# Fold matrices loaded ahead of the tokens, the weight products in earlier slots, and the second pass from slot 20

## What was changed

The eight `wt` row blocks are loaded and centred before slot 0, `a1` comes in eight pieces, and the first x tiles are asked for after the sixth to eighth weight sums. Four of the eight row blocks of the first product (eight PSUM banks) are accumulated as the pieces come (`q_early`). The other four go in slots 0 to 7, the second product goes in slots 8 to 15, and `wo` is staged from slot 5 for centring in slots 8 to 15. K tiles are prepared one slot further ahead (`turn_tile`, `norm_tile`) and run in slots 0 to 31 without a gap, so 12 of them instead of 8 lie in the second pass. B0 is 20 instead of 24, and SLOTS is 55 instead of 59. The kv pieces of the first sequence take three slots instead of four. The Q steps 12 to 31 have one slot each, from the fifth slot of the second pass on. The denominator of the first block comes one slot earlier and its scaling three slots earlier.

```diff
-B0 = 24
+B0 = 20
-FIRST_Q = 8
-FIRST_P = 16
+EARLY_Q = 4
+FIRST_P = 8
...
 def k_tile(T):
-    if 0 <= T < B0 + 4:
-        return T
-    return T - 2 if B0 + 6 <= T < B0 + 10 else None
+    return T if 0 <= T < NG else None
+def turn_tile(T):
+    if T < NT - 1:
+        return T + 1
+    return k_tile(T) if T >= NT else None
+def norm_tile(T):
+    if T < NT - 1:
+        return T + 2
+    return k_tile(T + 1) if T >= NT else None
 def q_at(T):
     s = T - B0
-    if 11 <= T < 23:
-        return [T - 11]
-    if s in (4, 5):
-        return [2 * s + 4, 2 * s + 5]
-    return [s + 8] if 8 <= s < 24 else []
+    if 8 <= T < B0:
+        return [T - 8]
+    return [s + 8] if 4 <= s < 24 else []
...
 # SyncE
             def load_first():
+                for n in range(3):
+                    stage(n)
                 e.dma_start(out=eye_f[:], in_=eye_d).then_inc(s_w["eye"], 16)
-                e.dma_start(out=xb_b[0][:], in_=wk_d).then_inc(s_xb[0], 16)
+                for n in range(3, NCH):
+                    stage(n)
+                e.wait_ge(g_w, NCH - 2)
+                e.dma_start(out=xb_b[NCH % 3][:], in_=wk_d).then_inc(s_xb[NCH % 3], 16)
...
 # GpSimd
-            big("a1", big_a1, a1_d)
+            for k in range(NCH):
+                e.dma_start(out=chunk(big_a1, k, D), in_=a1_d[rows(k), :]).then_inc(s_a1[k], 16)
...
+            for n in range(NCH):
+                centre(n)
             norm1(0)
+            norm1(1)
...
 # TensorE
+            def q_early():
+                for k in range(NCH):
+                    e.wait_ge(s_a1[k], 16)
+                    e.wait_ge(g_w, k + 1)
+                    for i, ps in enumerate((PS_A, PS_K, PS_G, PS_H)):
+                        for h in range(2):
+                            r = mm(ps[:, h * 512:(h + 1) * 512],
+                                   chunk(big_a1, k, D)[:, i * 128:(i + 1) * 128],
+                                   chunk(big_wt, k, D)[:, h * 512:(h + 1) * 512],
+                                   k == 0, k == NCH - 1)
+                            if k == NCH - 1:
+                                r.then_inc(p_qp, 1)
...
+            q_early()
             e.wait_ge(v_w, 2)
-            for T in range(SLOTS):
+            t1(0)
+            for T in range(NT):
+                k_feat(T)
+                if T + 1 < NT:
+                    t1(T + 1)
+                if T < FIRST_P:
+                    if T:
+                        gram(T - 1)
+                    q_half(EARLY_Q + T // 2, T % 2)
+                else:
+                    p_half(T - FIRST_P, 0)
+                    q_step(q_at(T)[0])
+                    gram(T - 1)
+                    p_half(T - FIRST_P, 1)
+            for T in range(NT, SLOTS):
...
 # ScalarE
+            for n in range(NCH):
+                weight_sums(n)
+                if n >= NCH - 3:
+                    load_a(n - NCH + 3)
+            for i in range(EARLY_Q):
+                q_out(i)
+            cache(0)
+            load_a(3)
+            for T in range(NT):
+                phi_k(T)
+                if T + 1 < NT:
+                    cache(T + 1)
+                load_a(T + 4)
+                if T >= NCH:
+                    phi_q(q_at(T)[0])
+                    weight_sums(T)
```

More of the change, by code:

```diff
@@ L24, with wt_index @@
 XW = NCH * XC
-B0 = 24
+B0 = 20
 SLOTS = B0 + NG + 3
-FIRST_Q = 8
-FIRST_P = 16
+EARLY_Q = 4
+FIRST_P = 8
 NSTAGE = 2 * NCH
 def k_tile(T):
-    if 0 <= T < B0 + 4:
-        return T
-    return T - 2 if B0 + 6 <= T < B0 + 10 else None
+    return T if 0 <= T < NG else None
[7 more added lines that the diff above has]
+    return k_tile(T + 1) if T >= NT else None
 def q_at(T):
     s = T - B0
-    if 11 <= T < 23:
-        return [T - 11]
-    if s in (4, 5):
-        return [2 * s + 4, 2 * s + 5]
-    return [s + 8] if 8 <= s < 24 else []
+    if 8 <= T < B0:
+        return [T - 8]
+    return [s + 8] if 4 <= s < 24 else []
 def den_at(T):
     s = T - B0
-    if T == 17:
+    if T == NT:
         return 0
-    return s // 4 + 1 if s % 4 == 0 and 0 <= s <= 24 else None
+    if s == 13:
+        return 4
+    return s // 4 + 1 if s % 4 == 0 and 0 <= s <= 24 and s != 12 else None
 def scale_at(T):
     s = T - B0
-    if T in (21, 22):
-        return 0, T - 21
-    return (s // 4 + 1, s % 4 - 2) if 0 <= s < 28 and s % 4 >= 2 else None
+    if T in (18, 19):
+        return 0, [T - 18]
+    if s in (14, 15):
+        return 4, [[], [1, 0]][s - 14]
+    return (s // 4 + 1, [s % 4 - 2]) if 0 <= s < 28 and s % 4 >= 2 else (None, [])
 def kv_at(T):
     s = T - B0
[L68 to L71, removed]
+    seq, step = (0, T - 17) if T < B0 else (1, s - 13)
+    return seq, {0: [None, 0, 1], 1: [2, 3, 4], 2: [5, 6, 7]}.get(step, [None] * 3)
+def wt_index(n):
+    return n if n < NCH else n + 1
 def b_tile(T):
@@ L135, in build_nc @@
     junk_b = A("junk_b", [128, D], BF16)
-    bias_b = xb_b[(NSTAGE + 1) % 3]
+    bias_b = rdbc_b.bitcast(F32)[:, 0:D]
     den_s = A("den_s", [128, 512], F32)
@@ L189, in ps_turn @@
             return ps_t[0]
-        return ps_th[1 if g in (B0, B0 + 6) else 0]
+        return ps_th[1 if g in (B0, B0 + 4, B0 + 8) else 0]
     def ps_turn2(g):
@@ L224, in build_nc @@
         s_out = [sem(f"out_stored{i}") for i in range(5)]
-        s_w = {n: sem(f"loaded_{n}") for n in ("eye", "wq", "wv", "a1", "a2")}
+        s_w = {n: sem(f"loaded_{n}") for n in ("eye", "wq", "wv", "bias", "a2")}
+        s_a1 = [sem(f"loaded_a1_{k}") for k in range(NCH)]
         s_last = sem("last_half_stored")
@@ L245, in build_nc @@
         v_q = sem("dve_q_piece")
+        a_q = sem("act_q_piece")
         v_p = sem("dve_p_piece")
@@ L294, in xb_index @@
         def xb_index(g):
-            return NSTAGE + 2 + g
+            return NSTAGE + 1 + g
         def wait_xb(e, n):
@@ L306, in load_first @@
             def load_first():
+                for n in range(3):
+                    stage(n)
                 e.dma_start(out=eye_f[:], in_=eye_d).then_inc(s_w["eye"], 16)
-                e.dma_start(out=xb_b[0][:], in_=wk_d).then_inc(s_xb[0], 16)
-            def stage(n):
-                if n >= 3:
+                for n in range(3, NCH):
+                    stage(n)
+                e.wait_ge(g_w, NCH - 2)
+                e.dma_start(out=xb_b[NCH % 3][:], in_=wk_d).then_inc(s_xb[NCH % 3], 16)
+                e.dma_start(out=bias_b, in_=bias_d.broadcast_to([128, D])
+                            ).then_inc(s_w["bias"], 16)
+            def stage(n):
+                if n == 10:
+                    e.wait_ge(v_w, 2)
+                elif n in (8, 9):
+                    e.wait_ge(g_w, n - 1)
+                elif n >= 3:
                     e.wait_ge(g_w, n - 2)
-                elif n == 2:
-                    e.wait_ge(v_w, 2)
-                src, i = wt_d if n < NCH else wo_d, n + 1
+                if NCH <= n < NCH + 3:
+                    e.wait_ge(g_xn, n - 3)
+                src, i = wt_d if n < NCH else wo_d, wt_index(n)
                 e.dma_start(out=xb_b[i % 3][:], in_=src[rows(n % NCH), :]).then_inc(s_xb[i % 3], 16)
[L318 to L321, removed]
             def load_b(g):
                 n = xb_index(g)
[L325 to L328, removed]
+                if g < 3:
+                    e.wait_ge(g_w, NSTAGE - 2 + g)
                 else:
@@ L350, in broadcast @@
                     e.wait_ge(v_q2, 4 * b)
+                else:
+                    e.wait_ge(v_p, 2 * NCH)
                 src = rden_d[b].rearrange("(c two) n -> two c n", two=2)
@@ L369, in _ @@
             load_first()
-            for n in range(3):
-                stage(n)
-            for T in range(-1, SLOTS):
+            for T in range(SLOTS):
                 s = T - B0
@@ L376, in _ @@
                     keep(b)
-                if 3 <= T + 3 < NSTAGE:
+                if NCH <= T + 3 < NSTAGE:
                     stage(T + 3)
[L379 to L384, removed]
+                if T == NT:
+                    for g in range(3):
+                        load_b(g)
                 if b is not None:
@@ L444, in centre @@
                 settle()
-                wait_xb(e, n + 1)
+                wait_xb(e, wt_index(n))
                 dst = big_wt if n < NCH else wo_b
-                e.tensor_scalar(chunk(dst, n % NCH, D), xb_b[(n + 1) % 3][:], nw_s[j][:], 1.0,
+                e.tensor_scalar(chunk(dst, n % NCH, D), xb_b[wt_index(n) % 3][:], nw_s[j][:], 1.0,
                                 ALU.add, ALU.mult).then_inc(g_w, 1)
@@ L506, in _ @@
             e.wait_ge(g_const, 7)
+            for n in range(NCH):
+                centre(n)
             norm1(0)
+            norm1(1)
             for T in range(SLOTS):
                 s = T - B0
-                if T < B0 and k_tile(T + 1) is not None:
-                    norm1(k_tile(T + 1))
-                if T < NSTAGE:
+                if T < B0 and norm_tile(T) is not None:
```

(145 more changed lines are left out.)

2 lines of the change are left out of this document (removed).

## The program it belongs to

```python
# x: (16, 2048, 1024), 16 heads of 64
q, k, v = per-head products of layernorm(x) with Wq, Wk, Wv
qf, kf = elu(q) + 1, elu(k) + 1
kv = einsum('bhsd,bhse->bhde', kf, v);  z = kf.sum(s)      # over a whole sequence
ctx = (qf @ kv) / (qf . z + 1e-6)
x = x + layernorm(combined_ctx @ Wo)
x = x + layernorm(tanh(layernorm(x) @ weight @ aux_weight1 @ aux_weight2 + bias))
```

## Baseline

| | before |
|---|---|
| median of three runs | 491.6 us (490.38 to 492.24) |
| the profiled execution | 491.97 us, span 489.4 us |
| PE, ACT, POOL, DVE busy | 386.7, 348.9, 312.2, 284.3 us |
| mean of one ACTIVATE on 128x1024 from PSUM, relu or exp | 1.02 us |
| x tile on the ScalarE queue, issue to landing | 4.2 us median over the run |

### Its profile

The page is one execution under the profiler, slowest core; times in us unless marked ns, Lnnn a source line. Parts: engine busy times, 40 slices in busy tenths (PEclk is TensorE's granted clock), DMA queues, the critical chain, the costliest instruction groups (busy, mean ns, idle before and its releaser), DMA issues.

```text
span 489.4 us, 9697 instructions; the slowest of 8 cores (484.5 to 489.6 us)
## 1 busy us (share of the span) xinstructions
PE 386.7 (79%) x2704; PEld 196.0 (40%) x2752; DVE 284.3 (58%) x343; ACT 348.9 (71%) x494; POOL 312.2 (64%) x494
## 2 busy tenths in 40 slices
PE   0434498988788887996788888998999989989971
PEld 0323344544434443442434434443444444444430
DVE  2344457889789944566665685676455364353323
ACT  1567647998788664786568869786888877676663
POOL 4567757785352656467788675676676776667655
PEclk9999999999999988999999999999999999999987
DMA  7999998554262246335522723652743554743204
GB/s 166 264 227 256 244 252 270 170 178 134 62 159 88 79 130 184 99 135 118 186 105 95 178 90 119 148 170 90 182 165 99 161 176 150 199 149 112 86 0 171
DMA packets 29875, 73.95 MB, mean 151 GB/s; under 512 B 4480, under 2 KB 12800, under 8 KB 29824
## 3 DMA queue, kind: packets, MB, share of 16 engines
q1 hardware_dynamic: 22848, 51.85, 34.7%
q10 hardware_dynamic: 4608, 16.78, 10.6%
q0 software_dynamic: 2368, 4.72, 6.9%
HBM read 60.88 MB, written 16.91 MB: 159 GB/s over the span
## 4 chain that ended last, share of the span: by engine, by line
PE 25%; issue 23%; POOL 20%; DVE 11%; ACT 9%; DMA 8%; POOLq 1%; ACTq 1%; DVEq 1%; SPq 0%
PE PS_H L538 11%; PE PS_A L538 7%; POOL r_s L423 7%; POOL ve_s L421 6%; DMA first<-x 5%; DVE big_aq L882 5%; DMA xb_b<-wt 3%; PE PS_K L538 3%; PE PS_G L538 2%; POOL big_aq L495 2%; POOL mb_s L490 2%; ACT exq_b L1014 2%; ACT junk_b L1081 1%; DVE kf_b L813 1%; DVE bn_s L803 1%
## 5 line engine op out<-in xcount | busy, mean ns | idle before, releaser
L538 PE MATMUL PS_H<-big_wt,xn2t_b 128*128 128x512 bf16 x426 | 99.4, 379 | 3.7 <-ACT den_s L1047 2.6
L423 POOL TENSOR_TENSOR r_s<-ve_s,pw_s 128x1 f32<-128x1 f32 x128 | 83.1, 649 | 19.2 <-POOL ve_s L421 0.4
L421 POOL TENSOR_SCALAR ve_s<-ss_s 128x1 f32<-128x1 f32 x96 | 32.3, 337 | 61.1 <-ACT junk_b L1081 44.7
L1081 ACT ACTIVATE junk_b<-big_aq,nm_s 128x1024 bf16<-128x1024 f32 x32 | 36.8, 1150 | 47.6 <-DVE big_aq L882 47.4
L538 PE MATMUL PS_A<-big_a,qf_b 128*128 128x512 bf16 x244 | 59.8, 393 | 10.4 <-DVE big_aq L882 9.7
L882 DVE SCALAR_TENSOR_TENSOR big_aq<-PS_A,r_s,xb_b 128x1024 f32<-128x1024 f32 x24 | 30.8, 1284 | 56.7 <-POOL r_s L423 56.7
L538 PEld LDWEIGHTS PS_H<-big_wt,xn2t_b 128*128 128x128 bf16 x432 | 40.8, 98 | 49.8 <-issue 5.7
L889 DVE SCALAR_TENSOR_TENSOR big_aq<-big_aq,r_s 128x1024 f32<-128x1024 f32 x31 | 39.6, 1277 | 19.8 <-POOL big_aq L466 19.8
L813 DVE SCALAR_TENSOR_TENSOR kf_b<-ex_b,kf_b 128x1024 bf16<-128x1024 bf16 x32 | 44.0, 1374 | 12.1 <-ACT ex_b L1004 11.5
L828 DVE SCALAR_TENSOR_TENSOR qf_b<-exq_b,qf_b 128x1024 bf16<-128x1024 bf16 x32 | 46.4, 1450 | 4.8 <-ACT exq_b L1014 4.8
L421 POOL TENSOR_SCALAR ve_s<-ag_s 128x1 f32<-128x1 f32 x32 | 16.0, 501 | 50.3 <-DVE ag_s L806 49.8
(11 more groups left out here) (113 smaller groups left out, 744.6 us busy)
## 6 DMA issues: line engine op xcount, KB each, us to landing
first<-x ACTq DMA_DIRECT2D x32, 512.0 KB, 4.2
xb_b<-x SPq DMA_DIRECT2D x32, 512.0 KB, 3.7
y<-big_aq SPq DMA_DIRECT2D x31, 512.0 KB, 2.8
rdbc_b<-rden_scratch SPq DMA_DIRECT2D x16, 512.0 KB, 7.2
xb_b<-wt SPq DMA_DIRECT2D x8, 512.0 KB, 13.5
xb_b<-wo SPq DMA_DIRECT2D x8, 512.0 KB, 7.6
big_a<-a POOLq DMA_DIRECT2D x1, 2048.0 KB, 45.6
big_aq<-a POOLq DMA_DIRECT2D x1, 2048.0 KB, 75.9
```

The source lines that it names most:

```text
L421: small(e.tensor_scalar(ve, var, scale, float(EPS_LN), ALU.mult, ALU.add))
L423: return e.tensor_tensor(dst, ve, pw_s[:], ALU.pow)
L538: return e.matmul(out, lhsT, rhs, start=start, stop=stop, skip_group_check=True)
L1081: e.activation(junk(), x1_b[g % 5], AF.Square, bias=nm1_s[:, g:g + 1], accum_out=ss_s[j][:, 1:2]).then_inc(a_s3, 1)
```

## A guess before measuring

The prediction took the start as bound by the DMA engines and TensorE as the second pass's limit. An earlier second pass gains 10 us and its growth costs 9.5: 491.6 - 10 + 9.5 = 491 us, range 483 to 499.

## Timing with the edit

Slower: a run takes 6.5% more time than it did.

The changed kernel takes 523.41 us (521.75 to 523.8, four runs) against 491.92 us of the kernel before beside it. The ratio is 1.0649, with a 95% interval of 1.0625 to 1.0673: 6.5% slower, where 491 us and a range of 483 to 499 had been forecast.

What follows compares the result with a forecast made beforehand.

Steps and rivals of the forecast that it cites:

- The start: Before slot 0: DMA engines bound; fold matrices need 29 us, tile 0 is copied at 40 us instead of 14.4.
- Slots 0 to 7: These slots, 47.2 us before while waiting for data, shrink to about 4.6 us each, putting tile 8 at 77 us.
- Slots 8 to 15: ScalarE nearly full and its load unchanged, so they stay at 49.4 us; tile 16 at 126 us instead of 111.
- Four slots fewer: Tile 16 to second pass: four Gram and kv slots, 34 us instead of 59.1; second pass begins at 160, not 170.
- A K tile in the second pass: Second pass: four more K tiles at about 1.7 us of TensorE, the limit there, cost 7 us.
- the meeting of K and Q on ScalarE: Eight second-pass slots: about 10 us of ScalarE against 8 to 9 of TensorE adds 2 to 3 us.
- the five terms: Whole kernel: tile 0 at 40 us, tile 8 at 77, tile 16 at 126, second pass at 160, that pass 9.5 longer.
- The bound of 499 us for the slower side: Whole kernel: denominator's DRAM trip and ScalarE in K-and-Q slots each stall the second pass some 4 us more; slower, chance 0.35.
- the denominator's trip: Second pass: first denominator's trip through DRAM, with two slots instead of four, might stall it some 4 us more.

## Looking back

### Why the prediction was wrong

**Main cause.** Tile 0 starts 32 us later because the fold matrices are loaded and centred ahead of it, and that delay is carried to the end except for 7 us. The kernel before with nothing changed but its first x tiles held until `a2` had landed shows it: tile 0 was 36.6 us late, 27.3 us of that reached the end, and the time was 5.5% longer (518.58 us). In the change, 32.2 - 7.0 = 25 of the 31.4 us by which the slowest core's span grew are of this kind. The other 6 us are what three later stretches leave together: +8.8 and +13.1, and -15.6 from the four slots fewer.

**The start was under-estimated.** I put the copy of tile 0 at 40 us, from 29 us of DMA work for the two matrices, and it came at 46.6. With `wq`, `wv` and `a2` asked for later it came at 42.9, and the kernel took 520.9 us. In the chain the last wait is for an x tile asked for at 31.7 us that took 11.3 us to land. It is tile 1: the cast of `wk` stood behind that tile's statistics on VectorE, and TensorE waited 2.6 us for it with tile 0 ready.

**Slots 0 to 7 gave back 7 us and not 10.** This step held in kind: with the data landed these slots are shorter. I had 37 us for them where they had taken 47.2; they took 40.2, and 39.0 in the kernel before with the held start, where nothing but the waits for DMA could go.

**Slots 8 to 15 did not stay at 49.4 us.** I took ScalarE's load as their limit, and the same load as staying. From the copy of tile 8 to that of tile 16 it took 58.1 us. One part is a miscount: the copies of tiles 0 to 15 now stand a slot ahead and that of tile 16 does not, so nine slots lie between. The one more (tile 8 to 9) took 4.6 us, and the other eight took 53.5 where eight had taken 49.4. Nor did the load stay: with a Q step in eight of these slots and not in five, ScalarE's busy time in the stretch rose from 40.4 to 46.3 us. It did not set the pace, though. Tiles 8 to 15 were held by a loop over two slots (turn, product, Q step, VectorE's second half, statistics, normalisation, next turn) of 13.2 us. With the statistics put ahead of the Q step on VectorE a slot went from 6.6 to 6.1 us, and the ratio from 1.0649 to 1.0582. From tile 15 to 16 it took 12.0 us (10.7 on the other seven cores), because the turn, no longer made one slot ahead, stands behind the work of two slots.

**Four slots fewer gave 15.6 us and not 25.** This is the step that was to pay for the late start. I had 34 us for the four slots that remain ahead of the second pass, where eight had taken 59.1, and they took 43.5. I counted the weight products as what fills these slots. When they leave, a slot with kv pieces is not shorter: slots 17 and 18 took 10.9 and 10.8 us (copies at 153.7, 164.7 and 175.4), where slots with the second product and two pieces had taken 7.1 to 7.8. The same chain of Gram turn, kv turn and eight pieces that had run over slots 17 to 22 in 46.1 us now runs over slots 16 to 19 in 43.5, with up to three pieces a slot. Each piece goes through one PSUM tile and waits for the copies of the piece before (in these slots TensorE waited 4.7 us for ScalarE's and 3.5 us for VectorE's), and the first of a slot waits for the copy of that slot's x tile out of the same PSUM tile (5.8 us).

The low clock has a smaller part. In the chain of one such slot TensorE has 3.8 us of 10.8, at half clock (recorded 0.50), so full clock could return less than 2 us of it. With 64 extra matmuls in these four slots the clock rose (0.67 to 0.87 from 160 to 200 us) while the slots grew to 52.2 us and the kernel took 533.02 us; one slot of that run, at full clock, would have taken about 9.5 us without the extra work, against 10.8 (an estimate from its trace). At 1.3 us a slot the stretch at 0.50, some three slots, makes about 4 of the 9.5 us by which I missed (an estimate too). The rest is the chain; no run changed how the pieces go through it.

With the second pass put back to slot 24 and the front part kept, the kernel took 529.45 us: the 24 first slots took 163.7 us against 155.6, so moving the products ahead did not shorten them in sum, and the earlier second pass is worth 1.3% by itself.

**A K tile in the second pass was priced on the wrong engine.** I took 1.7 us of TensorE each and 2 to 3 us for the meeting of K and Q on ScalarE, 9.5 in all. It was 13.1. A slot with both lasts 11.75 us, and its chain runs over GpSimd's small dependent operations. The kernel before already showed the price: its last K tiles in the second pass were 11.3 to 11.4 us apart. Slots without K tiles take about 8.6 us (from the end of the last K slot, 311.3 + 11.75 = 323.1 us, to 521.0 there are 23 slots), so a K tile costs about 3.1 us (an estimate). That the chain over GpSimd sets these slots is read from the trace; no run changed it.

The misses of the five terms, 6.6, 3.2, 9.1, 9.5 and 3.6 us, add up to the 32 us between 491 and 523, all on one side. The bound of 499 us for the slower side counted only the denominator's trip and ScalarE; four of the five misses were not in it.

### What to carry to other kernels

Loading constants first delays every tile: here by 32 us, and of such a delay three quarters (27.3 of 36.6 us) reached the end. Before it is credited with what it frees later, ask whether those later slots are held by the work that leaves them. Here slots 8 to 15 were held by a loop and slots 16 to 19 by the chain of kv pieces, and the second of these took nearly as long in four slots as in six. In a fixed order, each look-ahead has to be followed once around through all engines, since one statistic behind one late product made a loop over two slots. When look-ahead is added, count anew how many slots lie between two marks. And a tile's price is that of the engine that ends last in the slot it moves to, which can be the one with the small operations.

### What the runs showed of the hardware that I had not expected

The recorded granted clock can stand at 1.00 while TensorE works at half rate. In the kernel before with the held start TensorE was idle for 49.9 us, the record says 1.00 throughout, and eight 128x128 turns took 1.01 us, near the 1.03 us that they take in the changed kernel where the record says 0.50:

```profile
49.90 1.01 PE L565 MATMUL PS_A<-eye_b,first 128*128 128x128 bf16 x8 [49.90 <-POOL first L435]
...
118.92 0.61 PE L565 MATMUL PS_A<-eye_b,first 128*128 128x128 bf16 x8
```

and of the changed kernel

```profile
163.13 1.03 PE L591 MATMUL PS_A<-eye_b,first 128*128 128x128 bf16 x8
```

The kernel before shows 1.01 us in the same way for its turns between 17.5 and 60.5 us. So the turns tell the level where the record does not: 0.61 us goes with 2.4 GHz and 1.01 us with 1.2 GHz, and the mean clocks of the two kernels (0.978 and 0.915 on the slowest cores) overstate how much they differ. The Trainium skill's "TensorE: Matmul & The Clock Gate", in "What's actually happening", calls the throttled state the default that activity releases. The durations here agree with it (1.01 us first, 0.61 later); the recorded clock of the first stretch does not.

GpSimd's normalisation of an x tile takes 1.19 us alone and 2.24 us when it starts (116.16 us) just behind VectorE's combination of two SBUF tensors (116.10 us, 1.22 us long):

```profile
116.10 1.22 DVE L887 SCALAR_TENSOR_TENSOR qf_b<-exq_b,qf_b 128x1024 bf16<-128x1024 bf16 x1 [0.56 <-ACT exq_b L1085]
```

The Trainium skill's "SBUF — State Buffer", in "SBUF: two separate sides", describes a port pair that VectorE with two SBUF inputs and GpSimd hold in turn, each for a whole instruction. The sum 1.22 + 1.19 less the 0.06 us between their starts is 2.35, near the 2.24 measured.
